# First batch of a cross-attention kernel: query weights loaded by output block, x by half rows, the mask's cast moved

## The edit

For the first batch alone, the query weights are loaded in four blocks of 128 output columns and x in eight pieces of 128 by 512; each piece has its own split on ScalarE and VectorE. The order of the loads is now: first weight block, the first halves of x, the second halves, the other three weight blocks, the mask. PE waits for the half and the weight block that each tile reads, in place of all of them. The mask's cast to fp32 moves from VectorE to ScalarE in every batch, and in the first one the whole work on the mask comes behind the splits of x and of the query weights. The split of v's weights moves from after the fifth key tile to after the first on ScalarE, and from after the seventh to after the second on VectorE.

```diff
@@ loads (SyncE's queue)
+            def load_wq(o):
+                cols = slice(o * P, (o + 1) * P)
+                sp.dma_start(w_raw[0][:, :, cols], wqT[:, cols].rearrange("(c p) o -> p c o", p=P)
+                             ).then_inc(wq_in[o], 16)
+
+            def load_first_x(r, half):
+                cols = slice(half * HALF, (half + 1) * HALF)
+                sp.dma_start(raw[:, r, cols], x[0, r * P:(r + 1) * P, cols]
+                             ).then_inc((half_in, raw_in)[half][r], 16)
...
+            load_wq(0)
+            for half in range(NH):
+                for r in range(CT):
+                    load_first_x(r, half)
+            for o in range(1, CT):
+                load_wq(o)
             load_mask(0)
-            load_w(0, wqT)
-            for r in range(CT):
-                load_x(0, r)
...
@@ ScalarE
+            def query_weight_hi(o):
+                cols = slice(o * P, (o + 1) * P)
+                act.wait_ge(wq_in[o], 16)
+                act.activation(w_hi[:, 0, :, cols], w_raw[0][:, :, cols], ACT.Copy).then_inc(wq_hi_done, 1)
+
+            def first_part_hi(r, half):
+                cols = slice(half * HALF, (half + 1) * HALF)
+                act.wait_ge((half_in, raw_in)[half][r], 16)
+                act.activation(in_hi[:, r, cols], raw[:, r, cols], ACT.Copy).then_inc((first_hi, hi_done)[half], 1)
+
+            def cast_mask(b):
+
+                settled_wait(act, mask_in, 16 * b + 16)
+                settled_wait(act, mask_stored, 32 * CT * b)
+                wait(act, xm_done, 4 * b)
+                act.activation(mask_sb[:, :], mask_u8[:, :], ACT.Copy).then_inc(mask_done, 1)
...
-            weight_hi(0)
-            for r in range(CT):
-                part_hi(0, 0, r)
+            query_weight_hi(0)
+            for half in range(NH):
+                for r in range(CT):
+                    first_part_hi(r, half)
+            for o in range(1, CT):
+                query_weight_hi(o)
+            cast_mask(0)
             act.wait_ge(consts_in, 48)
+            act.wait_ge(wq_lo_done, CT)
...
                 for i in range(TILES):
                     evacuate_hi(b, 1, i)
-                    if first and i == CT:
+                    if first and i == 0:
                         weight_hi(2)
                     if not last and i < CT:
                         part_hi(b + 1, 0, i)
+                    if not last and i == CT:
+                        cast_mask(b + 1)
...
@@ VectorE
+            def query_weight_lo(o):
+                cols = slice(o * P, (o + 1) * P)
+                dve.wait_ge(wq_hi_done, o + 1)
+                dve.tensor_tensor(w_lo[:, 0, :, cols], w_raw[0][:, :, cols], w_hi[:, 0, :, cols].bitcast(F32),
+                                  ALU.subtract).then_inc(wq_lo_done, 1)
+
+            def first_part_lo(r, half):
+                cols = slice(half * HALF, (half + 1) * HALF)
+                dve.wait_ge((first_hi, hi_done)[half], r + 1)
+                dve.tensor_tensor(in_lo[:, r, cols], raw[:, r, cols], in_hi[:, r, cols].bitcast(F32),
+                                  ALU.subtract).then_inc((first_lo, lo_done)[half], 1)
...
             def take_mask(b):
 
-                settled_wait(dve, mask_in, 16 * b + 16)
                 settled_wait(dve, mask_stored, 32 * CT * b)
-                wait(dve, xm_done, 4 * b)
-                dve.tensor_copy(mask_sb[:, :], mask_u8[:, :]).then_inc(mask_done, 1)
                 dve.wait_ge(mask_done, b + 1)
...
+            query_weight_lo(0)
+            for half in range(NH):
+                for r in range(CT):
+                    first_part_lo(r, half)
+            for o in range(1, CT):
+                query_weight_lo(o)
             take_mask(0)
-            weight_lo(0)
-            for r in range(CT):
-                part_lo(0, 0, r)
...
                     evacuate_lo(b, 1, i)
-                    if first and i == CT + 2:
+                    if first and i == 1:
                         weight_lo(2)
...
@@ TensorE
                 for n in range(2):
-                    if first:
-                        pe.wait_ge(w_lo_done, n + 1)
-                    pe.wait_ge(lo_done, 8 * b + 4 + 4 * n)
+                    if first and n:
+                        pe.wait_ge(w_lo_done, 1)
+                    if not first or n:
+                        pe.wait_ge(lo_done, 8 * b + 4 + 4 * n)
                     for i in range(TILES):
+                        if first and n == 0 and i < NH:
+                            pe.wait_ge((first_lo, lo_done)[i], CT)
+                        if first and n == 0 and i % NH == 0:
+                            pe.wait_ge(wq_lo_done, i // NH + 1)
...
                 if first:
-                    pe.wait_ge(w_lo_done, 3)
+                    pe.wait_ge(w_lo_done, 2)
```

More of the change, by code:

```diff
@@ L246, in project @@
         w_in = [sem(f"w_in{i}") for i in range(3)]
+        wq_in = [sem(f"wq_in{o}") for o in range(CT)]
+        half_in = [sem(f"half_in{r}") for r in range(CT)]
+        wq_hi_done = sem("wq_hi_done")
+        wq_lo_done = sem("wq_lo_done")
+        first_hi = sem("first_hi")
+        first_lo = sem("first_lo")
         w_hi_done = sem("w_hi_done")
@@ L443, in _ @@
         def _(dve):
+            def query_weight_lo(o):
[8 more added lines that the diff above has]
+                                  ALU.subtract).then_inc((first_lo, lo_done)[half], 1)
             def weight_lo(j):
-                dve.wait_ge(w_hi_done, j + 1)
+                dve.wait_ge(w_hi_done, j)
                 dve.tensor_tensor(w_lo[:, j, :, :], w_raw[j], w_hi[:, j, :, :].bitcast(F32),
```

## The computation

```python
q = jnp.einsum('oc,bct->bot', Wq, x) + bq[None, :, None]
k = jnp.einsum('oc,bct->bot', Wk, kv) + bk[None, :, None]
v = jnp.einsum('oc,bct->bot', Wv, kv) + bv[None, :, None]
...
attn = jnp.einsum('bhqd,bhdk->bhqk', q * scale, k)
attn = jnp.where(kv_mask[:, :, None, :], attn, -jnp.inf)
attn = jax.nn.softmax(attn, axis=-1)
mean = jnp.einsum('bhqk,bhkd->bhqd', attn, v)
ex2 = jnp.einsum('bhqk,bhkd->bhqd', attn, v * v)
std = jnp.sqrt(jax.nn.relu(ex2 - mean * mean))
xn = _masked_instance_norm(x, mask)
out = (xn * std + mean) * mask.astype(x.dtype)
```

## Where the time went without the edit

| what | before |
|---|---|
| time, median of 3 runs (lowest to highest) | 2595.15 us (2594.33 to 2595.71) |
| the profiled execution's own time | 2595.92 us |
| its span | 2594.1 us |
| granted TensorE clock, mean | 0.991 |
| PE busy | 2528.4 us, 97% of the span |
| DVE (VectorE) busy | 2118.8 us, 82% |
| ACT (ScalarE) busy | 1630.6 us, 63% |
| PE busy in 0 to 20 us / 20 to 40 / 40 to 60 / 60 to 80 | 2.77 / 20.00 / 18.02 / 18.49 us |
| PE busy in 80 to 340 us | 260.00 us |
| first matmul starts; ScalarE's eviction of that tile starts | 17.23 us; 22.79 us |
| a 128x1024 activation on ACT | about 1.05 us |

### One profiled run, no edit

How to read it: one execution, slowest core, us unless ns; L and a number is a source line. 1 busy time by engine, 2 the same in 40 slices (tenths; PEclk the granted TensorE clock), 3 DMA queues, 4 the chain that set the end, 5 groups by cost and what they waited for, 6 DMA issues and landing times.

```text
span 2594.1 us, 46851 instructions
## 1 busy us (share of the span) xinstructions
PE 2528.4 (97%) x11008; PEld 1469.4 (57%) x11008; DVE 2118.8 (82%) x3336; ACT 1630.6 (63%) x2983; POOL 1865.0 (72%) x791
## 2 busy tenths in 40 slices
PE   7999999989999999999999999999999999999994
PEld 5888888765555555555555555555555555555541
DVE  6555555559999999999999999999999899999984
ACT  4333333226677777777677777777777777777774
POOL 1000000017899999999999999999999999999992
PEclk9999999989999999999999999999999999999997
DMA  7666666633333334333334433334334333333332
GB/s 251 230 229 228 225 229 227 216 108 83 97 100 100 99 99 110 102 99 107 99 103 108 108 107 99 99 107 106 103 103 103 101 102 108 101 99 99 99 85 74
DMA packets 220423, 327.75 MB, mean 126 GB/s; under 512 B 90401, under 2 KB 140577, under 8 KB 220385
## 3 DMA queue, kind: packets, MB, share of 16 engines
q1 hardware_dynamic: 220384, 327.29, 42.9%
HBM read 190.58 MB, written 101.97 MB: 113 GB/s over the span
## 4 chain that ended last, share of the span: by engine, by line
PE 75%; issue 1%; DMA 1%; ACT 0%; DVE 0%; POOL 0%; POOLq 0%; SPq 0%; ACTq 0%; DVEq 0%
PE pv L848 35%; PE qk_max L139 20%; PE score L836 18%; PE qk_max L862 2%; DMA recip<-recip_rows 0%; DMA recip_rows<-recip_m 0%; ACT probs L910 0%; POOLq L656 0%; DMA v_sb_<-v_rows 0%; SPq L787 0%; POOL mean_ L1108 0%; POOL sq L1109 0%; ACT sq L940 0%; DMA recip_mask<-mask_rows 0%; DMA sum_rows<-sum_sb 0%
## 5 line engine op out<-in xcount | busy, mean ns | idle before, releaser
L149 DVE TENSOR_REDUCE maxima<-qk_max 128x1 f32<-128x512 f32 x2048 | 1249.9, 682 | 157.4 <-PE qk_max L139 147.3
L910 ACT ACTIVATE probs<-score 128x512 f32<-128x512 f32 x2048 | 1030.5, 623 | 239.1 <-PE score L836 232.3
L848 PE MATMUL pv<-probs,vv_sb 128*64 128x512 f32 x4096 | 936.7, 599 | 0.0
L1091 POOL TENSOR_TENSOR last<-last,probs 128x1024 f32<-128x1024 f32 x378 | 901.1, 2384 | 32.4
L139 PE MATMUL qk_max<-k_sb,q_sb 97*128 97x512 f32 x2048 | 837.8, 410 | 9.2 <-PEq L210 6.8
L836 PE MATMUL score<-q_sb,k_sb 99*128 99x512 f32 x2048 | 817.1, 400 | 3.3 <-ACT probs L910 3.3
L1087 POOL TENSOR_TENSOR last<-probs 128x1024 f32<-128x1024 f32 x126 | 299.7, 2378 | 619.3 <-ACT probs L910 619.3
L848 PEld LDWEIGHTS pv<-probs,vv_sb 128*64 128x64 f32 x4096 | 271.6, 137 | 527.5 <-issue 481.3
L139 PEld LDWEIGHTS qk_max<-k_sb,q_sb 97*128 97x128 f32 x2048 | 389.5, 190 | 290.4 <-issue 213.7
L992 DVE TENSOR_REDUCE first<-probs 128x512 f32<-128x1536 f32 x256 | 484.6, 1893 | 15.6 <-ACT probs L910 15.4
L836 PEld LDWEIGHTS score<-q_sb,k_sb 99*128 99x128 f32 x2048 | 389.9, 191 | 114.4 <-ACT probs L910 39.2
(11 more groups left out here) (73 smaller groups left out, 1698.7 us busy)
## 6 DMA issues: line engine op xcount, KB each, us to landing
q_sb<-q_hi SPq DMA_DIRECT2D x256, 128.0 KB
k_sb<-k_hi SPq DMA_DIRECT2D x256, 128.0 KB
raw<-x SPq DMA_DIRECT2D x32, 512.0 KB, 7.0
raw<-kv SPq DMA_DIRECT2D x32, 512.0 KB, 3.3
q_hi<-out_hi SPq DMA_DIRECT2D x32, 512.0 KB, 2.7
q_lo<-out_lo SPq DMA_DIRECT2D x32, 512.0 KB, 4.0
k_hi<-out_hi SPq DMA_DIRECT2D x32, 512.0 KB, 2.7
k_lo<-out_lo SPq DMA_DIRECT2D x32, 512.0 KB, 3.6
```

Of the source, the lines that this page charges most:

```text
L149: dve.tensor_reduce(self.maxima[:, at:at + 1], self.qk_max[:, (n // 2 + 1) % 2, n % 2, :], AX_X, ALU.max).then_inc(self.max_taken, 1)
L848: mm = pe.matmul(pv[64 * half:64 * half + 64, :], vv_sb[:, j, kt, :], probs[:, j % 2, kt, cols], start=(kt == 0), stop=(kt == KT - 1))
L910: act.activation(probs[:, j % 2, kt, cols], score[:, bank_of(i), :], ACT.Exp, scale=SCALE).then_inc(probs_ready, 1)
L1091: pool.tensor_tensor(last5[:, :], last5[:, :], probs[:, j % 2, kt, :], ALU.add).then_inc(last_added, 1)
```

## Expected

The prediction took PE's first-batch waits as all that could move the end. About 6 us surviving to the keys plus most of 1.5 us for v's weights made about 7 us: 2588.0 us, range 2584.8 to 2591.8.

## On the chip

New time over old: 0.9973, so close to no change.

| what | before | after |
|---|---|---|
| time, median of 11 runs (lowest to highest) | 2595.57 us (2593.97 to 2596.92) | 2588.57 us (2586.14 to 2589.46) |
| ratio, 95% interval | | 0.9973 (0.9964 to 0.9982) |
| the profiled execution's own time; its span | 2595.92; 2594.1 us | 2588.14; 2586.3 us |
| granted clock, mean | 0.991 | 0.990 |

A forecast was written before the change was run, and what follows sets the result against it.

The forecast's parts named there:

- PE's start: First batch: PE needs one weight block and half of x, 1.25 MB in place of 3.1, and starts near 10 us.
- the keys hang on VectorE's first eviction: First batch: kv loads wait for VectorE's mask products, which follow its first eviction; 20 us lie between eviction and keys.
- That eviction: VectorE's first eviction, now also waiting for the mask, comes at 16.5 to 19.7 us, depending on the narrow blocks' rate.
- the wait before the keys: PE's 1.8 us wait grows: of its 7 us earlier start, 4 to 7 survive to the keys, likeliest 6.
- PE's wait of 1.5 us for v's weights: First batch: casting v's weights earlier removes most of PE's 1.5 us wait for their low part.
- the sum: Gain surviving to the keys, likeliest 6 us, plus most of the 1.5 us wait for v's weights: about 7 us.
- The premise that only the waits of the first batch can move the end: Everything after the first batch is unchanged, so only PE's waits of 17.2, 1.8 and 1.5 us can move the end.
- The rival that was named: Eviction again at 23 us, PE at lower clock for 2 us before the keys: 2596 us; no separate chance given.

## Looking back

### Why the prediction was right

The measured 2588.57 us lies 0.6 us from the 2588.0 forecast, and the range held it. The main cause of the gain is the one forecast: PE begins the first batch after 1.25 MB of loads in place of 3.1, its first product comes at 8.91 us in place of 17.23, and the first batch's path to the keys (the first tile of k on PE) and to v shortens with it. Before it, PE did nothing for 17.2 us, and in the next six batches nothing gave the lead away: at the end of the seventh batch it was still the 9.76 us of the first. So the mask's cast, which moved to ScalarE in those batches too, neither cost nor brought anything there.

- PE's start was forecast near 10 us. It came at 8.91, and at 8.45 to 9.57 in five traces with the same loads ahead of it. With the query weights in one load and x in whole rows again, all else kept, it came at 15.31 us: by these single traces the mask's place brings 1.9 us of the start, the pieces 6.4. That kernel's median was 2591.52 us, so of the 7.0 us by the medians 2.95 fall away with the pieces, and no run of it was as fast as the slowest of the changed kernel. At v's first eviction the two traces are 5.2 us apart; in them the second stage, which both kernels share, gives 2.1 us of that back. Why the medians are closer than 5.2 us is open.
- That the keys hang on VectorE's first eviction, and not on PE's start, was right. The keys followed that eviction by 20.1 us before and by 19.0 after; with the mask loaded behind all the other weights, PE still began at 9.57 us, but the eviction came at 24.58 and the keys 19.2 us after it.
- That eviction was forecast at 16.5 to 19.7 us, depending on the rate of the narrow weight blocks. It came at 16.82, near the early end, so 7.8 us reached the keys where 6 was likeliest and 7 the most; the wait before the keys grew only from 1.8 to 2.4 us in the trace. The chain from the eviction to the keys also runs 1 us shorter: VectorE's mask products follow each other by 2.45 us, where they came 2.7 to 3.1 us apart while each waited for PE's next tile.
- Most of PE's wait of 1.5 us for v's weights was forecast to go with their earlier split. It went, and with the split put back to its old place it came again, with 1.4 us.
- So the mis-sized term is the gain of the first batch: the sum was 7 us, 6 at the keys and about 1 behind them. Measured were 7.8 and 1.9, and v's first eviction came 9.76 us earlier.
- The premise that only the waits of the first batch can move the end did not hold: PE's lower clock after a short wait later on stood in the sum with nothing. In the profiled execution a wait of 2.2 us in the last batch, for a mask row of the first head, came with 3.4 us at 1.2 GHz, and the lead fell from 9.76 to 8.43 us; the kernel before had waited 2.4 us at that place and kept 2.4 GHz in its trace. With the first head started one tile later, the wait and the fall were both gone, that batch was 3.9 us shorter, and the median was 2584.76 us. How much of this is the clock in the timed runs isn't shown, since the wait itself went with it and either kernel may fall there in some executions.
- The rival that was named, the lower clock in a longer wait before the keys at a price of 2 us, is real, but comes in some executions only. It wasn't there in the changed kernel's trace (wait 2.4 us); in another execution of the same first batch, after a wait of 3.4 us, it cost 2.45 us on the first key tile. No row tells how often it strikes in the 11 timed runs, which spread from 2586.14 to 2589.46 us.
- From 8.43 us at the end of the projections the lead fell to 7.8 us at the end of the span. That is no more than the scatter of the second stage, which the change leaves as it is: from the last eviction of v to the end it took 2036.6 us before and 2037.2 after, and 2034.0 to 2035.9 in the traces of the six experiments. The medians of the timed runs are another 0.8 us closer to each other than the two traces.

So the mechanism of the first batch was right, its gain was forecast 2.8 us too small, and a cost behind it was left out. That the time was met within 0.6 us is luck: these two and the scatter between executions nearly cancelled.

### What to carry to other kernels

At the start of a kernel, where one engine waits for all its loads, sort and cut the loads by what the first tile reads: in single traces that gave 6.4 us of start here, and moving one load of 128 KB out of the head of the queue 1.9 us. Then follow the path on from the first eviction rather than from the first product, where the next stage's loads hang on it as they do here; what the eviction waits for (here a mask loaded last, and two small operations on it) comes next. The lead gained early lasted as long as PE was never idle, 9.76 us over six batches; so look for the first wait downstream and count what the clock does around it.

### What the runs showed of the hardware

The granted clock of TensorE has two levels in these traces, 0.50 and 1.00 of 2.4 GHz, with fp32 matmuls of 512 columns 0.43 and 0.23 us apart. The Trainium skill's page "TensorE: Matmul & The Clock Gate", section "What's actually happening", says the level is one of two and never between; the traces agree. At the very start the column can't be trusted: it reads 1.00 from 8.9 to 14 us of the changed kernel, where the matmuls of the first tile are 0.43 us apart.

Waits of nearly the same length were followed by either level. Ahead of the keys, PE kept 2.4 GHz after waits of 1.5, 1.7, 1.8, 2.1 and 2.4 us and fell to 1.2 GHz with waits of 2.7, 3.4 and 3.6 us. At the mask row of the last batch it kept 2.4 GHz in three traces (waits of 2.4, 2.1 and 2.4 us) and fell in four (2.2, 2.4, 2.3 and 2.4 us). Each fall at that row made the batch 1.3 to 1.9 us longer, 77.3 to 77.5 us from v to v against 75.7 to 75.9.

A fall need not come inside the wait. In three of the four at the mask row PE had already gone on at 2.4 GHz and fell 0.6 to 0.7 us later, and with the wait of 2.7 us ahead of the keys 1.1 us later. Here is the mask row with the mask's load put back to the head of the queue; the granted clock falls at 486.2 us:

```profile
485.62 0.70 PE L139 MATMUL qk_max<-k_sb,q_sb 97*128 97x512 f32 x2 [2.40 <-DMA k_sb<-mask_bias_rows]
486.16 0.57 PE L650 MATMUL proj<-in_hi,w_hi 128*128 128x512 f32 x1
486.53 0.63 PE L650 MATMUL proj<-in_lo,w_hi 128*128 128x512 f32 x1
```

A mask of 128 KB, one row repeated to 128 partitions, was dear at the head of the queue: put back there, it made PE's first product come 2.7 us later. In the slice from 2.25 to 3.375 us DMA moved 119 GB/s before the change and 81 with the mask put back, against 271 to 330 in the six traces that begin with the query weights. The next slice doesn't part them: 130 and 269 against 138 to 353.
